# Who writes the one-hot rows of the dense head's tables: VectorE, one operation a row, in place of ScalarE, two operations a row

## The diff under test

`hit` moves from ScalarE's program to VectorE's, at the same places among the passes. A row was written as relu(put - put * |iota - index|), with an Abs and a Relu activation and a float32 tile between them; it is now written as (iota == index) * put by one tensor_scalar with a bf16 iota. The indices are kept as they are and no longer negated, the negated values go, `hits` has one buffer in place of two, and the semaphores between the two engines for it go.

```diff
+    iota_b = sb("iota_b", [P, NKEYS], BF16)
...
-    off = sb("off", [P, 4, NKEYS])
-    hits = [sb(f"hits{i}", [P, TOPK, NKEYS], BF16) for i in range(2)]
+    hits = sb("hits", [P, TOPK, NKEYS], BF16)
...
-            pe.wait_ge(hits_ready, m * 4 + 4)
+            pe.wait_ge(hits_ready, m + 1)
             pe.wait_ge(sum_taken, m)
             for a in range(TOPK):
-                mm = pe.matmul(sum_ps[:, g % 2, :], ident_b[:, :], hits[g % 2][:, a, :], start=(a == 0),
+                mm = pe.matmul(sum_ps[:, g % 2, :], ident_b[:, :], hits[:, a, :], start=(a == 0),
                                stop=(a == TOPK - 1))
...
-        def hit(b, half, g, part):
-
-            u, side = g // 2, 1 - g % 2
-            m = b * 8 + (half * 4 + g)
-            if part == 0:
-                act.wait_ge(neg_i_ready, b * 2 + (half + 1))
-                act.wait_ge(put_ready, b * 2 + (half + 1))
-                act.wait_ge(sum_ready, past(m - 1))
-            four = range(part * 4, part * 4 + 4)
-            act.wait_ge(hits_ready, m * 4 + part)
-            for i, a in enumerate(four):
-                last = act.activation(off[:, i, :], iota_f[:, :], ACT.Abs, bias=neg_i_d[:, u, side, a:a + 1])
-            last.then_inc(off_ready, 1)
-            act.wait_ge(off_ready, m * 4 + (part + 1))
-            for i, a in enumerate(four):
-                last = act.activation(hits[g % 2][:, a, :], off[:, i, :], ACT.Relu, bias=put[:, u, side, a:a + 1],
-                                      scale=neg_put[:, u, side, a:a + 1])
-            last.then_inc(hits_ready, 1)
...
         def pairs_dense(b):
-            after(link(dve.tensor_scalar(neg_i_d[:, :, :, :], top_i_d[:, :, :, :], -1.0, None, ALU.mult)))
-            dve.sem_inc(neg_i_ready, 1)
+            link(dve.tensor_copy(top_f_d[:, :, :, :], top_i_d[:, :, :, :]))
...
-            after(link(dve.tensor_scalar(neg_put[:, :, 0, :], put[:, :, 0, :], -1.0, None, ALU.mult)))
-            dve.sem_inc(put_ready, 1)
+
+        def hit(b, half, g, part):
+
+            u, side = g // 2, 1 - g % 2
+            for a in range(part * 4, part * 4 + 4):
+                last = dve.tensor_scalar(hits[:, a, :], iota_b[:, :], top_f_d[:, u, side, a:a + 1],
+                                         put[:, u, side, a:a + 1], ALU.is_equal, ALU.mult)
+                last = link(last) if a < TOPK - 1 else last
+            if part == 3:
+                last.then_inc(hits_ready, 1)
...
                 a = attend_no(b, n, 0, first, last)
                 k = passes(b, k, w[0], first)
+                hit_part(0)
...
                 k = passes(b, k, w[1], first)
+                hit_part(1)
...
                 k = passes(b, k, w[2], first)
                 negate(a, t)
+                hit_part(2)
...
                 k = passes(b, k, w[3], first)
+                hit_part(3)
```

More of the change, by code:

```diff
@@ L164, in program @@
     top_i_d = sb("top_i_d", [P, 2, SIDES, TOPK], U32)
-    neg_i_d = sb("neg_i_d", [P, 2, SIDES, TOPK])
+    top_f_d = sb("top_f_d", [P, 2, SIDES, TOPK])
     cand_d = sb("cand_d", [P, 2, NCAND])
@@ L174, in program @@
     put = sb("put", [P, 2, SIDES, TOPK])
-    neg_put = sb("neg_put", [P, 2, SIDES, TOPK])
-    off = sb("off", [P, 4, NKEYS])
-    hits = [sb(f"hits{i}", [P, TOPK, NKEYS], BF16) for i in range(2)]
+    hits = sb("hits", [P, TOPK, NKEYS], BF16)
     count_sb = sb("count_sb", [P, 2, NKEYS])
@@ L232, in program @@
     q_d_ready, q_d_copied = sem("q_d_ready"), sem("q_d_copied")
-    neg_i_ready, put_ready = sem("neg_i_ready"), sem("put_ready")
     gap_d_ready, wexp_d_ready, z_ready, shift_ready = (
         sem("gap_d_ready"), sem("wexp_d_ready"), sem("z_ready"), sem("shift_ready"))
-    off_ready, hits_ready, sum_ready, sum_taken = (
-        sem("off_ready"), sem("hits_ready"), sem("sum_ready"), sem("sum_taken"))
+    hits_ready, sum_ready, sum_taken = sem("hits_ready"), sem("sum_ready"), sem("sum_taken")
     expo_ready, wide_ready = sem("expo_ready"), sem("wide_ready")
@@ L778, in first @@
             weights_dense(0, 0)
-            for g in range(4):
-                for part in range(4):
-                    hit(0, 0, g, part)
             raise_(0, 0)
@@ L811, in batch @@
                     half, of_d, o = 0, b + 1, n - PREP[0]
-                def hit_part(part):
-                    if half is not None and 3 <= o <= 6:
-                        hit(of_d, half, o - 3, part)
                 a = attend_no(b, n, 0, first, last)
@@ L824, in batch @@
                     gnn_adj(b + 1)
-                hit_part(0)
                 k = passes(b, k, w[1], first, last)
@@ L831, in batch @@
                     root(b * 2 + 3)
-                hit_part(1)
                 k = passes(b, k, w[2], first, last)
@@ L838, in batch @@
                 exponent(a, t)
-                hit_part(2)
                 k = passes(b, k, w[3], first, last)
                 take_probT(a, t)
-                hit_part(3)
                 k = passes(b, k, w[4], first, last)
@@ L889, in setup @@
                 link(dve.tensor_copy(band_mask[:, i, i * TOKENS:(i + 1) * TOKENS], token_of[:, :]))
+            link(dve.tensor_copy(iota_b[:, :], iota_i[:, :]))
             for u in range(2):
                 link(dve.tensor_scalar(put[:, u, 1, :], iota_f[:, 0:TOPK], -1.0, float(TOPK), ALU.mult, ALU.add))
-                link(dve.tensor_scalar(neg_put[:, u, 1, :], iota_f[:, 0:TOPK], float(TOPK), None, ALU.subtract))
             link(dve.tensor_copy(iota_ps, iota_i[:, 0:NCAND]))
@@ L1179, in first @@
             for g in range(4):
+                for part in range(4):
+                    hit(0, 0, g, part)
                 take_sum(0, 0, g)
@@ L1198, in batch, with hit_part @@
                     half, of_d, o = 0, b + 1, n - PREP[0]
+                def hit_part(part):
+                    if half is not None and 3 <= o <= 6:
+                        hit(of_d, half, o - 3, part)
                 a = attend_no(b, n, 0, first, last)
                 k = passes(b, k, w[0], first)
+                hit_part(0)
                 if more and t % 2 == 0:
```

## The computation

```python
x = x + gnn(layernorm(x), adj, W_msg, W_upd, bias)
x = x + ffn(layernorm(x), Wq_pk, pk_keys, Wq, keys_table, values_table, Wo)

def ffn(x, ...):                     # 8 heads, 128 keys a side, top 16
    q = (x @ Wq).reshape(b, n, HEADS, DIM) * DIM ** (-0.5)
    # _pk: top 16 of 128 scores on each of two sides, all 16x16 sums of the
    # two sides, top 16 of those, softmax over these 16, and the rows they name
    kv_scores, indices = _pk(x, Wq_pk, pk_keys)
    k = jnp.einsum('bnhk,bnhkd->bnhd', kv_scores, keys_table[ind])
    v = jnp.einsum('bnhk,bnhkd->bnhd', kv_scores, values_table[ind])
    sim = where(causal, einsum('bihd,bjhd->bhij', q, k), -big)
    out = einsum('bhij,bjhd->bhid', softmax(sim), v)
    return out.reshape(b, n, HEADS * DIM) @ Wo
```

## The kernel as it stood

| | |
|---|---|
| median of three runs | 16592.1 us (16578.0 to 16620.66) |
| the profiled execution | 16607.18 us, span 16605.4 us |
| mean granted TensorE clock | 0.766 |
| PE busy | 9316.8 us (56%) |
| DVE busy | 6760.2 us (41%) |
| ACT busy | 6317.2 us (38%) |
| POOL busy | 6783.2 us (41%) |

### Profiler output for the unedited kernel

How to read it: one execution, slowest core, us unless ns; L and a number is a source line. 1 busy time by engine, 2 the same in 40 slices (tenths; PEclk the granted TensorE clock), 3 DMA queues, 4 the chain that set the end, 5 groups by cost and what they waited for, 6 DMA issues and landing times.

```text
span 16605.4 us, 184090 instructions
## 1 busy us (share of the span) xinstructions
PE 9316.8 (56%) x51232; PEld 7008.0 (42%) x51232; DVE 6760.2 (41%) x29991; ACT 6317.2 (38%) x18259; POOL 6783.2 (41%) x7177
## 2 busy tenths in 40 slices
PE   4555555555555555555555555555555555555555
PEld 3444444444444444444444444443444434444444
DVE  4443434434344443443434434344344443434433
ACT  4334343343433434333343333434334343343442
POOL 3444434344344443444434444444443444444334
PEclk6777777777777777777777777777777777777777
DMA  2322222222222322222222222222222222222222
GB/s 82 99 91 93 91 88 94 87 95 90 90 94 90 97 90 88 96 91 94 87 90 93 91 96 89 91 94 93 93 88 92 92 90 94 87 93 94 87 93 88
DMA packets 446002, 1517.01 MB, mean 91 GB/s; under 512 B 123760, under 2 KB 141552, under 8 KB 379248
## 3 DMA queue, kind: packets, MB, share of 16 engines
q0 software_dynamic: 344064, 939.98, 18.9%
q1 hardware_dynamic: 100848, 564.37, 9.5%
HBM read 1499.66 MB, written 4.19 MB: 91 GB/s over the span
## 4 chain that ended last, share of the span: by engine, by line
PE 29%; another core or an unknown queue 26%; ACT 16%; issue 15%; DVE 13%; DVEq 0%; ACTq 0%; DMA 0%; SPq 0%
PE dense_ps L462 12%; DVE wide L1125 5%; PE wideT_ps L448 4%; ACT expo L714 4%; ACT hits L700 3%; ACT off L696 3%; ACT wideT L630 3%; PE score_ps L498 2%; PE comb_ps L570 2%; PE probT_ps L504 2%; PE front_ps L402 2%; PE score_ps L438 1%; PE comb_ps L429 1%; PE probT_ps L492 1%
## 5 line engine op out<-in xcount | busy, mean ns | idle before, releaser
L337 POOL DMA_INDIRECT got<-in_table,rows x7168 | 6781.3, 946 | 9785.2 <-PE comb_ps L570 7565.8
L462 PE MATMUL dense_ps<-tab,wideT 128*128 128x256 f32 x16384 | 4956.7, 457 | 8.7 <-issue 8.3
L448 PE MATMUL wideT_ps<-ident,wide 128*128 128x128 f32 x8192 | 1601.4, 328 | 5787.6 <-ACT wideT L630 3617.0
L462 PEld LDWEIGHTS dense_ps<-tab,wideT 128*128 128x128 f32 x16384 | 3693.5, 237 | 588.2 <-issue 13.7
L448 PEld LDWEIGHTS wideT_ps<-ident,wide 128*128 128x128 f32 x8192 | 1067.7, 165 | 6543.6 <-issue 5379.6
L1125 DVE SCALAR_TENSOR_TENSOR wide<-const_ps,rank,expo 128x128 f32<-128x128 f32 x8192 | 2301.5, 343 | 2037.3 <-ACT expo L714 885.9
L714 ACT ACTIVATE expo<-sim_d,shift 128x128 f32<-128x128 f32 x8192 | 2595.7, 393 | 0.4
L630 ACT ACTIVATE wideT<-wideT_ps 128x512 f32<-128x512 f32 x2048 | 1208.9, 590 | 1225.2 <-remote 757.3
L630 ACT ACTIVATE probT<-probT_ps 128x128 f32<-128x128 f32 (+3 forms) x512 | 223.6, 437 | 3125.3 <-remote 2145.1
L1147 DVE SCALAR_TENSOR_TENSOR acc<-probT_ps,prob_inv,acc 128x128 f32<-128x128 f32 x448 | 156.9, 350 | 3038.6 <-PE probT_ps L504 2873.3
L1135 DVE CUSTOM_DVE_ANT_0 neg<-score_ps,mask 128x128 f32<-128x128 f32 (+3 forms) x512 | 251.1, 490 | 2161.4 <-remote 1613.3
(11 more groups left out here) (158 smaller groups left out, 8527.9 us busy)
## 6 DMA issues: line engine op xcount, KB each, us to landing
tab<-in_dense SPq DMA_DIRECT2D x512, 1024.0 KB
got<-in_table,rows POOLq DMA_INDIRECT x7168
adj_i<-in_adj SPq DMA_DIRECT2D x16, 1024.0 KB, 7.2
x_in<-in_x SPq DMA_DIRECT2D x16, 256.0 KB, 4.7
out<-fin SPq DMA_DIRECT2D x16, 256.0 KB, 5.2
tab<-in_wqpk_t SPq DMA_DIRECT2D x1, 512.0 KB, 10.7
tab<-in_keys_t SPq DMA_DIRECT2D x1, 512.0 KB, 14.6
wq_sb<-in_wq SPq DMA_DIRECT2D x1, 512.0 KB, 13.4
```

Of the source, the lines that this page charges most:

```text
L337: pool.indirect_dma_start(out=got[t % 2][:, g, :], out_offset=None, in_=table, in_offset=bass.IndirectOffsetOnAxis(ap=rows[buf(h)][:, t * ...
L448: mm = pe.transpose(wideT_ps[:, q * P:(q + 1) * P], wide[k % 2][:, q, :], ident[:, :])
L462: mm = pe.matmul(dense_ps[:, v * 2 * D:(v + 1) * 2 * D], wideT[k % 2][:, (2 * u + v) * P:(2 * u + v + 1) * P], tab[(k // CHUNK) % 2][:, (2 ...
```

## Expected

No engine was full (56% at most); a chain round ScalarE, VectorE and TensorE for each dense-head pass set the time. 11.5 us for four slots, times 32, gave 370 us, plus some 20 us: 16,200 us, range 15,980 to 16,420 us.

## Measured

Change in run time: -3.7%.

The kernel after takes 15996.51 us (median of 8 runs, 15964.8 to 16019.62), the kernel before 16603.31 us (8 runs): a ratio of 0.9634, 95% interval 0.9623 to 0.9646. That is 607 us less, or 4.7 us for each of the 128 tables. 392 us were forecast.

The account below looks back on a forecast made before the run.

Parts of the forecast that it names:

- ScalarE's rows stand in the chain that goes round the engines, and the four slots that write tables show what they cost: ScalarE's Abs and Relu operations, 11.65 us a table, stand between its copies and exponentials of the dense head's passes.
- Four slots with tables last 27.0 us longer than the next four: Slots of 162.4 us against 135.4 us: 27.0 us of four times 11.65 us, and all else tables cause, on the path.
- Half of VectorE's time, 2 us a table, is on the path: VectorE's 2048 new operations take 3.6 to 5.5 us a table; about half on the path, 8 us in four slots.
- TensorE's sum of the 16 rows stays on the path with 1.87 us a table: TensorE's sum of 16 rows stays, put wholly on the path: 1.87 us a table, 7.5 us in four slots.
- The sum: Gain for four slots with tables: 27.0 - 7.5 - 8 = 11.5 us, times 32 (16 batches, two halves): 370 us.
- Some 20 us more, on top of 11.5 us, because nothing overlaps the first four tables, ahead of the loop: Ahead of the loop, the first four tables overlap with nothing, so some 20 us more are gained there.
- The strongest way to the other side: ScalarE's operations mostly hidden, giving back 2 us a table; VectorE's 5.5 us wholly in the chain: about 17,040 us; slower 0.06.

## Review

### Why the prediction was right in direction and range, and short by a third

The main cause of the 607 us: the one-hot rows took 11.65 us of ScalarE's time for each of 128 tables (16 rows make a table, and eight of the 28 slots of a batch, its steps, write one each), between its copies and exponentials of the passes of the dense head, and half of that, 5.9 us, was on the path, the chain of waits that sets the time. On VectorE they take 4.0 us, of which 1.1 to 1.2 us are on the path. 5.9 - 1.2 = 4.7 us a table, times 128, is the measured gain. That was shown by a kernel which wrote no rows for 124 of the 128 tables: it took 15754.7 us where the kernel before beside it took 16482.0 us (ratio 0.955; the change itself has 0.9634), and its eight slots with tables lasted 278.3 us a batch, against 325.8 us before and 288.1 us after.

A part of the gain reached the time through TensorE. The four slots with tables of one batch, before and after (us; busy us and instructions of PE, PEld, DVE, ACT and POOL; granted clock, DMA share, GB/s):

```profile
5401.91:5564.32 162.41, 91.03 (x510) 69.58 (x509) 58.55 (x252) 87.25 (x257) 60.51 (x64) 0.77 0.27 86
```

```profile
5173.41:5315.28 141.87, 84.00 (x510) 64.35 (x509) 72.92 (x322) 44.23 (x130) 60.57 (x65) 0.80 0.31 99
```

TensorE's 510 matmuls are the same, and took 84.00 us in place of 91.03 us, at a mean granted clock of 0.80 in place of 0.77. Averaged over 14 batches TensorE was busy for 178.4 us in the eight slots before and for 169.1 us after, 9.3 us less, where a batch lost 39.3 us; in the other slots it was 403.5 and 404.2 us. How much of the 9.3 us was on the path was not measured; what was is contained in the 5.9 us of ScalarE's rows.

The forecast of 16,200 us promised 392 us. Its range began at 15,980 us, and the measured 15996.5 us lies just inside: the path was right, three of its terms were not.

Point by point:

- *ScalarE's rows stand in the chain that goes round the engines, and the four slots that write tables show what they cost*: right. Of 39.3 us that a batch lost, 37.7 us were lost in the slots with tables. On the chain of waits of the four slots of one batch, before and after (shares of the stretch, by line):

```profile
by line: another core or an unknown queue 19.8%; issue 12.6%; PE dense_ps L462 12.2%; ACT hits L700 11.1%; ACT off L696 10.5%; ACT expo L714 6.6%; PE wideT_ps L448 4.0%; ACT wideT L630 3.9%; PE comb_ps L429 3.4%; DVE wide L1125 2.5%; PE sco
```

```profile
by line: another core or an unknown queue 32.9%; PE dense_ps L459 14.8%; DVE wide L1099 9.0%; issue 6.8%; PE wideT_ps L445 5.6%; DVE hits L1062 3.2%; ACT wideT L627 2.9%; PE comb_ps L426 2.5%; ACT expo L692 2.5%; PE score_ps L495 1.8%; PE p
```

  ScalarE's rows held 11.1 + 10.5 = 21.6% of 162.4 us, 8.8 us a table; VectorE's hold 3.2% of 141.9 us, 1.1 us a table, which is also what leaving them out saved. For ScalarE the share on the chain overstates it: leaving its rows out is worth 5.9 us. Other waits took their place: those whose releaser the profile doesn't show ("another core or an unknown queue") grew from 19.8% of 162.4 us (32 us) to 32.9% of 141.9 us (47 us).

- *Four slots with tables last 27.0 us longer than the next four*: right in size. With neither the rows nor 15 of the 16 matmuls of each sum the eight slots last 269.2 us, so tables cost 325.8 - 269.2 = 56.6 us a batch, or 28.3 us for four. The 27.0 us came from a single batch; over 14 batches the same reading gives 25.7 us.

- *Half of VectorE's time, 2 us a table, is on the path*: this is a term that was mis-sized. It is 1.1 us by the time of the kernel without rows (0.7 to 1.5 us by the intervals), 28% of 4.0 us. Four tables then cost 4.5 us and not 8 us. The guess of a half was taken from VectorE's mean wait ahead of a pass, about 1 us; the parts also fall into other, longer waits. In the kernel after, the last part of a slot (timeline):

```profile
5257.01 0.97 DVE L1062 TENSOR_SCALAR hits<-iota_b,top_f_d,put 128x128 bf16<-128x128 bf16 x4
...
5257.90 1.81 DVE L989 TENSOR_TENSOR onehot<-onehot,const_ps 128x1600 f32<-128x1600 f32 x1
...
5261.81 1.13 DVE L1099 SCALAR_TENSOR_TENSOR wide<-const_ps,rank,expo 128x128 f32<-128x128 f32 x4 [2.10 <-remote]
...
5266.25 0.95 POOL L334 DMA_INDIRECT got<-in_table,rows  x1 [0.30 <-issue]
...
5270.30 0.38 ACT L627 ACTIVATE probT<-probT_ps 128x256 f32<-128x256 f32 x1 [14.87 <-remote]
```

  VectorE still waits 2.10 us behind the four rows, and ScalarE waits 14.87 us for something that the profile doesn't name, until long after the rows are done. The chain of waits passes them by, with one wait of 14.85 us from 5255.43 on: this part cost nothing here. That wait ended 3.1 us after the last of the 16 gathers that GpSimd starts in a slot (5266.25 + 0.95), and so did most of its kind: of ScalarE's waits of over 8 us ahead of `probT`, 137 of 163 before and 139 of 210 after ended 2.9 to 3.5 us after a slot's last gather. This suggests that work done by then hides behind GpSimd's gathers; it is not shown, as no run changed the gathers.

  With every row written twice the kernel took 16101.5 us (ratio 0.9768), 1.7 us more for each table. VectorE's busy time rose by 4.2 us a table, its idle time between the rows by 2.6 us, so 25% of that came onto the path, about the share of the first 4.0 us.

- *TensorE's sum of the 16 rows stays on the path with 1.87 us a table*: right that it is on the path, but mis-sized too. With one matmul in place of 16 the kernel took 15729.5 us (ratio 0.9542), so 15 matmuls cost 1.2 us a table, 4.8 us for four and not 7.5 us. The row that gave 1.87 us came from a stretch at about half the clock. The windows around one sum before (the first line) and one after, in the same columns as above:

```profile
5437.00:5439.00 2.00, 2.00 (x18) 1.80 (x17) 0.00 (x0) 0.00 (x0) 0.00 (x0) 0.53 0.04 8
```

```profile
5275.20:5276.40 1.20, 1.20 (x19) 1.08 (x18) 0.00 (x0) 0.00 (x0) 0.00 (x0) 1.00 0.00 0
```

  The granted clock was 0.53, near the level of 1.2 GHz, and 1.00, the level of 2.4 GHz. All sums together, before and after (busy us, mean ns of one matmul | idle before, releaser):

```profile
L429 PE MATMUL comb_ps<-hits,ident_b 128*128 128x128 bf16 x2048 | 188.0, 265 | 53.0 <-ACT hits L700 53.0
```

```profile
L426 PE MATMUL comb_ps<-hits,ident_b 128*128 128x128 bf16 x2048 | 148.2, 230 | 27.3 <-DVE hits L1062 27.3
```

  That is 188.0 / 128 = 1.47 us a sum before and 1.16 us after. So 1.87 us was the price of a slow sum and not of the mean one, and the sum became shorter with the change, though its 16 matmuls stayed the same.

- The sum: 27.0 - 7.5 - 8 = 11.5 us for four tables was forecast, and (325.8 - 288.1) / 2 = 18.9 us were measured. The two terms explain 2.7 + 3.5 us of the 7.4 us of difference, and the excess, 28.3 in place of 27.0 us, another 1.3 us.

- *Some 20 us more, on top of 11.5 us, because nothing overlaps the first four tables, ahead of the loop*: mis-sized a little. The first slot's first gather comes at 143.33 us in place of 167.31 us, 24.0 us earlier and not 31.5 us. With it the sum closes: 31 groups of four in slots, 31 x 18.9 = 586 us, and 24 us make 610 us, where 607 us were measured.

- *The strongest way to the other side*, 17,040 us, needed ScalarE's rows to be mostly hidden and VectorE's to be wholly on the path. The measured 5.9 us and 1.1 us a table exclude both.

How much is due to the engine and how much to the number of operations? The kernel before with the Relu alone on ScalarE, one operation a row, took 16121.9 us (ratio 0.9776): 60% of the gain, 360 of 603 us, came with that. The rest came with the engine, where 16 rows take 4.0 us in place of the 6.5 us of the Relu alone, and 28% of them instead of 48% is on the path. The wait between Abs and Relu went with the Abs; its part was not measured apart.

The Trainium skill, "Perfetto Trace Analysis", section "Optimization Strategies", says to look, when the matmul engine idles for others, at the engines that block the critical path. Here the traces agree: no engine was over 57% busy, and with ScalarE's rows out of the chain TensorE's waits for ScalarE's copy of `wideT` fell from 3617.0 to 2408.7 us, and all its idle time ahead of the transposes from 5787.6 to 5328.1 us.

### What to carry to other kernels

Where engines hand work round a chain, compare a stretch that has the work in question with one that is the same without it: 27.0 us read in that way from one batch, and 25.7 us from 14, held within a tenth of the measured 28.3 us, while the shares of what stayed, guessed from a mean wait and from a single row, were off by a third and more. Work moved into another engine's waits can be cheap: 28% of VectorE's 4.0 us was on the path here. Before a single row of TensorE prices a term, read the granted clock of its stretch, and take the mean of the group beside it: 1.47 us here, where the row had 1.87 us. And when an experiment adds work, read from its trace how much it added: writing the rows twice took some 6.8 us more of VectorE's time a table, and not 4.0 us.

### What the runs showed of the hardware

The bf16 tensor_scalar with two per-partition scalars took 307 ns (median; mean 322 ns) for 128x128, hardly less than float32 tensor_scalars with two such scalars (means of 341 and 363 ns in the same trace), and more than a float32 copy (227 ns). These are times from start to end; four rows behind each other took 0.97 us together. The Trainium skill, "VectorE: DVE Perf Modes", section "The perf-mode tier table", puts a bf16 tensor_scalar in SBUF at four elements a cycle and a float32 one at two. By the fixed term of about 150 cycles that the page's section on the TRN2 errata gives, and 0.96 GHz, an estimate is (150 + 32) / 0.96 = 190 ns. The copy agrees with the estimate from the same figures, (150 + 64) / 0.96 = 223 ns; the rows do not agree with theirs, and the measurement decides. At one element a cycle the same estimate would be (150 + 128) / 0.96 = 290 ns, near the rows; whether they ran at that rate was not tried.
